# Expert layer: the second product with its two operands exchanged on TensorE

**Trace summary.** How to read it: one execution, slowest core, us unless ns; L and a number is a source line. 1 busy time by engine, 2 the same in 40 slices (tenths; PEclk the granted TensorE clock), 3 DMA queues, 4 the chain that set the end, 5 groups by cost and what they waited for, 6 DMA issues and landing times. The chain is left out here.

```text
span 3743.4 us, 68365 instructions
## 1 busy us (share of the span) xinstructions
PE 3332.3 (89%) x25798; PEld 2463.8 (66%) x25798; DVE 1985.1 (53%) x3691; ACT 1527.4 (41%) x3147; POOL 1502.7 (40%) x1269
## 2 busy tenths in 40 slices
PE   5948989898989899999958999999489999999998
PEld 4923656565656666665634665656378888888887
DVE  5132666666676666665633434444355555555554
ACT  2114646565565555552612554445222222222221
POOL 0002525253435353442512333433445555555554
PEclk9976999999999999997978999999789999999999
DMA  4365355554637373732331001110244445444542
GB/s 164 128 161 164 105 149 139 140 143 142 151 125 174 103 178 100 179 90 64 104 65 39 26 27 44 49 35 35 80 136 125 117 127 132 124 126 110 138 127 64
DMA packets 344613, 414.84 MB, mean 111 GB/s; under 512 B 87208, under 2 KB 307560, under 8 KB 339744
## 3 DMA queue, kind: packets, MB, share of 16 engines
q1 hardware_dynamic: 329248, 382.67, 36.1%
q0 software_dynamic: 15040, 27.80, 4.1%
HBM read 287.09 MB, written 151.95 MB: 117 GB/s over the span
## 5 line engine op out<-in xcount | busy, mean ns | idle before, releaser
L1689 POOL TENSOR_TENSOR wr<-stage,wr 128x768 fp32r<-128x768 f32 x228 | 431.6, 1943 | 447.6 <-DVE wr L1835 447.6
L1741 PE MATMUL pd<-wr,hr 128*128 128x384 f32 x2736 | 518.0, 337 | 10.0 <-DVE yo L1856 9.9
L688 POOL TENSOR_TENSOR pr<-ug,wt 128x768 f32<-128x768 f32 (+5 forms) x192 | 200.2, 1043 | 805.0 <-DMA ug<-us 406.0
L1729 PE MATMUL pu<-xb,wr 128*128 128x512 f32 x2052 | 517.4, 396 | 1.4 <-DVE xb L1848 1.4
L1741 PEld LDWEIGHTS pd<-wr,hr 128*128 128x128 f32 x2736 | 485.2, 188 | 35.0 <-issue 16.9
L1729 PEld LDWEIGHTS pu<-xb,wr 128*128 128x128 f32 x2052 | 379.8, 188 | 72.0 <-DVE xb L1848 1.8
L1781 ACT ACTIVATE hs<-pu,b1e 128x512 f32<-128x512 f32 x228 | 157.3, 690 | 654.2 <-PE pu L1729 654.1
L837 ACT ACTIVATE pt<-ptp 128x512 f32<-128x512 f32 x512 | 274.7, 587 | 358.9 <-PE ptp L582 358.5
L726 DVE CUSTOM_DVE_ANT_0 pr<-ps_s,pr 128x1024 f32<-128x1024 f32 x256 | 313.0, 1225 | 196.2 <-PE ps_s L569 188.0
L1870 DVE CAST hr<-hs 128x512 fp32r<-128x512 f32 x228 | 177.8, 780 | 330.2 <-ACT hs L1781 329.8
L684 POOL TENSOR_TENSOR pr<-ug,wt 128x32 f32<-128x32 f32 (+5 forms) x192 | 200.2, 1043 | 372.7 <-PE rtp L597 370.6
(11 more groups left out here) (228 smaller groups left out, 5459.5 us busy)
## 6 DMA issues: line engine op xcount, KB each, us to landing
stage<-in_w SPq DMA_DIRECT2D x456, 192.0 KB, 2.6
ug<-us SPq DMA_DIRECT2D x1024, 60.0 KB, 2.2
us<-kk SPq DMA_DIRECT2D x96, 480.0 KB, 2.6
xg<-blank SPq DMA_DIRECT2D x132, 196.0 KB, 3.0
tvx<-tve SPq DMA_DIRECT2D x120, 192.0 KB, 3.4
us<-pt SPq DMA_DIRECT2D x32, 480.0 KB, 2.6
xr<-xg SPq DMA_DIRECT2D x19, 784.0 KB, 4.5
qg<-qs SPq DMA_DIRECT2D x128, 96.0 KB, 2.8
```

The source lines that it names most:

```text
L1689: pool.tensor_tensor(wr[:, LO, j % WRING], stage[:, j % SRING], wr[:, HI, j % WRING].bitcast(F32), ALU.subtract).then_inc(w_lo, 1)
L1729: mm = pe.matmul(pu[:, j % RING, :], wr[:, a, j % WRING, c, :], xb[:, i % 2, b, c, :], start=(n == 0), stop=(n == 3 * CT - 1))
L1741: mm = pe.matmul(pd[:, t, 0:C], hr[:, a, j % RING, t * P:(t + 1) * P], wr[:, b, j % WRING, CT:2 * CT, :], start=(q == 0 and n == 0), stop= ...
```

**Timings so far.**

- median of 3 runs: 3744.58 us (3743.62 to 3746.56)
- the profiled execution's own time, and its span: 3745.13 us, 3743.4 us
- expert stage: first and last second-product matmul: 2739.0 and 3725.1 us
- 3200 to 3400 us: PE busy: 198.37 of 200.00 us
- same stretch: DVE, POOL, ACT busy: 114.62, 110.06, 46.95 us
- same stretch: granted TensorE clock: 1.00
- L1729 first product, L1741 second product: 517.4 us (x2052), 518.0 us (x2736)

**Task.**

```python
def _L1_ffn_ref(x, gate_w, gate_b, w1, b1, w2, b2):      # DIM 384, HID 1536, 4 experts, top 2
    probs = jax.nn.softmax(jnp.einsum('bsd,de->bse', x, gate_w) + gate_b, axis=-1)
    ...
    masked = masked / (jnp.sum(masked, axis=-1, keepdims=True) + 1e-09)
    h = jax.nn.gelu(jnp.einsum('bsd,edh->ebsh', x, w1) + b1[:, None, None, :], approximate=False)
    y = jnp.einsum('ebsh,ehd->ebsd', h, w2) + b2[:, None, None, :]
    return jnp.einsum('bse,ebsd->bsd', masked, y)
```

**Modification.** The second product loads w2 and moves 512 columns of the activations, so pd holds channels by tokens: three blocks of nine matmuls in all for each step. At a tile's end ScalarE drains the three blocks into yt and adds the second bias. In steps 2 to 5 of the next tile, TensorE turns one block of 128 tokens a step back (three transposes into py), and in steps 3 to 6 VectorE scales one block a step by the gates into yo. The last tile's drain, turns and scaling stand behind the last step. GpSimd issues the adds to the output at its step 10 instead of 6.

```diff
-        b2g = s.sb("b2g", [P, TT, C])
+        yt = s.sb("yte", [P, CT, TB])
...
-        pd = s.ps("pd", [P, TT, 512])
+        pd = s.ps("pd", [P, CT, 512])
+        py = s.ps("pye", [P, 512])
...
-                    if j >= HT and j % HT == 6:
+                    if j >= HT and j % HT == 10:
                         scatter_add(j // HT - 1)
...
                 def second(j):
                     i, q = divmod(j, HT)
                     pe.wait_ge(h_lo, j + 1)
-                    for t in range(TT):
+                    for c in range(CT):
                         if q == 0 and i >= 1:
-                            pe.wait_ge(summed, TT * (i - 1) + t + 1)
+                            pe.wait_ge(drained, CT * (i - 1) + c + 1)
                         for n, (a, b) in enumerate(PASSES):
-                            mm = pe.matmul(pd[:, t, 0:C], hr[:, a, j % RING, t * P:(t + 1) * P],
-                                           wr[:, b, j % WRING, CT:2 * CT, :],
+                            mm = pe.matmul(pd[:, c, :], wr[:, b, j % WRING, CT + c, :], hr[:, a, j % RING, :],
                                            start=(q == 0 and n == 0), stop=(q == HT - 1 and n == 2))
                     mm.then_inc(down, 1)
...
+                def turn_out(i, t):
+                    pe.wait_ge(drained, CT * (i + 1))
+                    pe.wait_ge(summed, TT * i + t)
+                    for c in range(CT):
+                        mm = pe.matmul(py[:, c * P:(c + 1) * P], yt[:, c, t * P:(t + 1) * P], ident[:], start=True, stop=True,
+                                       is_transpose=True)
+                    mm.then_inc(y_turned, 1)
...
+                    if j >= HT and j < NJ and LAG <= j % HT < LAG + TT:
+                        turn_out(j // HT - 1, j % HT - LAG)
+                for t in range(TT):
+                    turn_out(TILES - 1, t)
...
-                def gate_b2(i, t):
-                    act.wait_ge(gated, 2 * (i + 1))
+                def drain(i):
+                    act.wait_ge(down, HT * (i + 1))
                     if i >= 1:
-                        act.wait_ge(summed, TT * (i - 1) + t + 1)
-                    act.activation(b2g[:, t], b2e[:, i % 2], ACT.Copy, scale=gt[:, i % 2, t:t + 1]).then_inc(b2_gated, 1)
+                        act.wait_ge(y_turned, TT * i)
+                    for c in range(CT):
+                        act.activation(yt[:, c], pd[:, c], ACT.Identity, bias=b2e[:, i % 2, c:c + 1]).then_inc(drained, 1)
...
-                    if 2 <= q < 2 + TT:
-                        gate_b2(i, q - 2)
+                    if i >= 1 and q == LAG - 1:
+                        drain(i - 1)
...
-                def sums(i):
-                    dve.wait_ge(down, HT * (i + 1))
-                    dve.wait_ge(b2_gated, TT * (i + 1))
-                    if i >= 2:
+                def out_rows(i, t):
+                    dve.wait_ge(y_turned, TT * i + t + 1)
+                    if t == 0 and i >= 2:
                         dve.wait_ge(added, 16 * TT * (i - 1))
-                    for t in range(TT):
-                        dve.scalar_tensor_tensor(out=yo[:, i % 2, t], in0=pd[:, t, 0:C], scalar=gt[:, i % 2, t:t + 1],
-                                                 in1=b2g[:, t], op0=ALU.mult, op1=ALU.add).then_inc(summed, 1)
+                    dve.tensor_scalar(yo[:, i % 2, t], py[:, 0:C], gt[:, i % 3, t:t + 1], None, ALU.mult).then_inc(summed, 1)
...
+                    if j + AHEAD < NJ:
+                        split_w(j + AHEAD)
+                    if i >= 1 and LAG < q <= LAG + TT:
+                        out_rows(i - 1, q - LAG - 1)
```

More of the change, by code:

```diff
@@ L1601, in experts @@
         b1e = s.sb("b1e", [P, 2, HT])
-        b2e = s.sb("b2e", [P, 2, C])
-        b2g = s.sb("b2g", [P, TT, C])
+        b2e = s.sb("b2e", [P, 2, CT])
+        yt = s.sb("yte", [P, CT, TB])
         count_i = s.sb("count_i", [P, 32], I32)
@@ L1614, in experts @@
         tile_b = s.sb("tile_b", [P, TILES], I32)
-        gt = s.sb("gt", [P, 2, TT])
+        gt = s.sb("gt", [P, 3, TT])
         gall = s.sb("gall", [P, TT, EXPERTS])
-        ids = s.sb("ids", [P, 2, TT], U32)
+        ids = s.sb("ids", [P, 3, TT], U32)
         pu = s.ps("pu", [P, RING, 512])
-        pd = s.ps("pd", [P, TT, 512])
+        pd = s.ps("pd", [P, CT, 512])
         px = s.ps("px", [P, 512])
+        py = s.ps("pye", [P, 512])
         made = s.sem("made")
@@ L1630, in experts @@
         gated = s.sem("gated")
-        b2_gated = s.sem("b2_gated")
+        drained, y_turned = s.sem("drained"), s.sem("y_turned_e")
         up, gelu = s.sem("up"), s.sem("gelu")
@@ L1652, in load_tile @@
                         sp.wait_ge(gelu, HT * (i - 1))
-                        sp.wait_ge(b2_gated, TT * (i - 1))
+                        sp.wait_ge(drained, CT * (i - 1))
                     sp.dma_start(xr[:, i % 2], xg[bass.ds(b, 1)].rearrange("a (s p) c -> p (a s) c", p=P)).then_inc(xr_in[i % 2], 16)
                     sp.dma_start(b1e[:, i % 2], b1[:, bass.ds(e, 1), :].rearrange("p e m -> p (e m)")).then_inc(b_in[i % 2], 16)
-                    sp.dma_start(b2e[:, i % 2], b2[bass.ds(e, 1), :].broadcast_to([P, C])).then_inc(b_in[i % 2], 16)
+                    sp.dma_start(b2e[:, i % 2], b2[:, bass.ds(e, 1), :].rearrange("p e c -> p (e c)")).then_inc(b_in[i % 2], 16)
                 def load_weights(j):
@@ L1697, in scatter_add @@
                     for t in range(TT):
-                        pool.indirect_dma_start(out, bass.IndirectOffsetOnAxis(ap=ids[:, i % 2, t:t + 1], axis=0),
+                        pool.indirect_dma_start(out, bass.IndirectOffsetOnAxis(ap=ids[:, i % 3, t:t + 1], axis=0),
                                                 yo[:, i % 2, t, :], None, compute_op=ALU.add).then_inc(added, 16)
@@ L1736, in second @@
                     pe.wait_ge(h_lo, j + 1)
-                    for t in range(TT):
+                    for c in range(CT):
                         if q == 0 and i >= 1:
-                            pe.wait_ge(summed, TT * (i - 1) + t + 1)
+                            pe.wait_ge(drained, CT * (i - 1) + c + 1)
                         for n, (a, b) in enumerate(PASSES):
-                            mm = pe.matmul(pd[:, t, 0:C], hr[:, a, j % RING, t * P:(t + 1) * P],
-                                           wr[:, b, j % WRING, CT:2 * CT, :],
+                            mm = pe.matmul(pd[:, c, :], wr[:, b, j % WRING, CT + c, :], hr[:, a, j % RING, :],
                                            start=(q == 0 and n == 0), stop=(q == HT - 1 and n == 2))
                     mm.then_inc(down, 1)
-                pe.wait_ge(listed, 2)
+                def turn_out(i, t):
[5 more added lines that the diff above has]
+                    mm.then_inc(y_turned, 1)
                 for c in range(CT):
@@ L1781, in _ @@
                     act.activation(hs[:, j % RING], pu[:, j % RING, :], ACT.Gelu, bias=b1e[:, i % 2, q:q + 1]).then_inc(gelu, 1)
-                    if 2 <= q < 2 + TT:
-                        gate_b2(i, q - 2)
+                    if i >= 1 and q == LAG - 1:
+                        drain(i - 1)
                     if XTURN <= q < XTURN + CT and i + 1 < TILES:
                         split_x(i + 1, q - XTURN)
+                drain(TILES - 1)
             @block.vector
@@ L1838, in gate_tile @@
                     dve.wait_ge(xr_in[i % 2], 16 * (i // 2 + 1))
-                    if i >= 2:
-                        dve.wait_ge(added, 16 * TT * (i - 1))
-                    dve.tensor_copy(ids[:, i % 2], xr[:, i % 2, :, TOKEN].bitcast(U32)).then_inc(gated, 1)
+                    if i >= 3:
+                        dve.wait_ge(added, 16 * TT * (i - 2))
+                    dve.tensor_copy(ids[:, i % 3], xr[:, i % 2, :, TOKEN].bitcast(U32)).then_inc(gated, 1)
                     step(dve.tensor_tensor(gall[:], xr[:, i % 2, :, GATE:GATE + EXPERTS],
                                            own[:, i:i + 1, :].broadcast_to([P, TT, EXPERTS]), ALU.mult))
-                    dve.tensor_reduce(gt[:, i % 2], gall[:], AX_X, ALU.add).then_inc(gated, 1)
+                    dve.tensor_reduce(gt[:, i % 3], gall[:], AX_X, ALU.add).then_inc(gated, 1)
                 def split_x(i, c):
@@ L1863, in _ @@
                     split_x(0, c)
-                for j in range(NJ + LAG):
+                for j in range(NJ):
                     i, q = divmod(j, HT)
[L1866 to L1882, removed]
+                    dve.wait_ge(gelu, j + 1)
+                    if j >= RING:
+                        dve.wait_ge(down, j - RING + 1)
+                    dve.tensor_copy(hr[:, HI, j % RING], hs[:, j % RING]).then_inc(h_hi, 1)
+                    dve.wait_ge(h_hi, j + 1)
+                    dve.tensor_tensor(hr[:, LO, j % RING], hs[:, j % RING], hr[:, HI, j % RING].bitcast(F32),
+                                      ALU.subtract).then_inc(h_lo, 1)
+                    if j + AHEAD < NJ:
```

(12 more changed lines are left out.)

**Forecast.** TensorE was taken as the bound, busy 198.37 of 200 us in the expert stage. Steps -35, tile ends -15, transposes +25, waits +81 and last tile +4 gave +60 us: 3804 us, range 3780 to 3824.

**After the run.** The kernel now needs 7.1% more time.

The changed kernel takes 4010.05 us (median of 4 runs, 4006.34 to 4013.86) against 3745.12 us before: ratio 1.0708, 95% interval 1.0689 to 1.0726. It is 265 us slower, where +60 was forecast. The profiled execution spans 4007.3 us at a mean granted clock of 0.927 (0.95 before).

A forecast was written before the change was run, and what follows sets the result against it.

The forecast's parts named there:

- shorter steps: TensorE in the expert stage: second product shaped like the first, about 0.15 us less a step, 35 us over 228 steps.
- free tile end: TensorE at a tile's end: no wait for VectorE to clear pd, returning 0.84 us at 18 ends, 15 us.
- transposes: New on TensorE: 76 groups of three, some 0.33 us each, 25 us in all.
- waits at the transposes: TensorE idle some 1.5 us, three times in each of 18 tiles, until VectorE scales the block before: 81 us.
- tail: After the last step: the last tile's drain, turns and scaling in series add about 4 us.
- ScalarE's drains fit under a first product: At a tile's end: ScalarE's three drains fit under the 2 us of the first product before the second.
- nothing gives an idle stretch of TensorE back: Expert stage: the 81 us of idleness stays, as every later step is chained to TensorE.
- strongest way to the other side: Waits at the turns hidden by early scaling or queued matmuls, leaving about 3723 us; chance of faster 0.06.

**Why the prediction was wrong.**

- **The main cause was missed: the guard on a load.** The forecast added up what changes on TensorE (shorter steps, a free tile end, transposes, waits at the transposes, a tail) and put the loads at nothing, without a reason; that term failed. The change replaced the condition under which the sync queue loads the next tile. Before, the queue waited for a gating of the second bias that ScalarE does in steps 2 to 5 of the tile two before, ahead of that tile's last gelu, which the queue waits for anyway; after, it waits for the drain of pd, which comes 11.3 us after the last gelu of that tile. The weights of step 4 are issued behind that load, so they come late at each of 17 tiles: VectorE waits 211.4 us for them in the stage instead of 44.9, and TensorE 84.1 us for activations that lie behind the late weights in VectorE's order. With a third slot for the second bias, and so the guard one tile earlier, and nothing else, the kernel took 3827.57 instead of 4010.05 us: 182.5 of the 265 us. The same kind of wait put alone into the kernel before, for the last second product of the tile two before, took it from 3746.12 to 3938.35 us. The forecast's statement that ScalarE's drains fit under a first product was right for TensorE and said nothing of who else waits for the drain.
- **A second miss was the clock.** The forecast said that nothing gives an idle stretch of TensorE back, and its sum had no term for the clock. Behind idle stretches of 4.5 to 5.7 us it fell to 0.50, and groups of nine matmuls took up to 4.2 instead of 2.2 us. Of the 180.5 us by which the stage shrank with the earlier guard (1240.7 to 1060.2 us from first to last matmul of the second product), 113 us are waits of TensorE (84.1, and 104.0 less 75.1); the 67 us left are mostly the slow groups of each tile, which exceed 2.2 us by 64 us in all. The Trainium skill, "TensorE: Matmul & The Clock Gate", HAM oscillation, describes a kernel in which the wait for a transfer between groups of matmuls brings the clock down anew before each group. The trace agrees, with VectorE standing between the late transfer and TensorE: the clock was 0.82 in one such idle stretch and 0.50 behind it, slow groups follow the stretch at each of 17 tiles, and the clock is 1.00 where the waits are short.
- **The two delays are not simply added.** The late guard costs 182.5 us while the transposes wait for the scaling, and 127.8 us when VectorE scales first in its step (3871.13 with the late guard, 3743.36 with the early one). Some 55 us thus appear only with both together. The traces account for them: the late guard adds 28.9 us to the waits at the transposes in the first case (75.1 to 104.0) and 2.8 us in the second (2.4 to 5.2), and the slow groups exceed 2.2 us by 64 us in the first case and 34 us in the second.
- **The wait at the transposes was right in mechanism, and its size was close.** The forecast was 54 waits of 1.5 us, 81 us, since one buffer is scaled behind the weight split (its rows add up to 1.56 us). With the guard early, a step with a waiting transpose lasted 5.99 us (3201.39 - 3195.40) and one without the wait 4.47, so 1.5 us each; moving the scaling to the start of VectorE's step took the kernel from 3827.57 to 3743.36 us, 84.2 us. With the guard late the same move is worth 138.9 us, which the forecast's chain without a clock does not give.
- **The shorter steps were over-rated.** Nine loads for 512 columns were put at 2.02 us; with both products of that shape a plain step lasts 4.08 us, 2.04 for each, so 0.11 us is saved on 4.19 and not 0.15: 25 us in 228 steps, not 35. The Trainium skill, "TensorE: Matmul & The Clock Gate", Back-to-back issue gap, gives some 216 ns for an isolated matmul of 512 columns at full clock and some 131 ns for each in a stream of weight loads and matmuls; this trace, a stream, has 227 ns (4.08 us over 18), and the measurement decides.
- **The transposes and the tail were under-rated a little.** A group of three costs 0.39 us, not 0.33: 30 us in 76 groups, not 25. The trace before had it already, as three quarters of the 0.53 us of four loads is 0.40. From the last second product to the end the changed order takes 24.0 us (4007.3 - 3983.3) against 18.3 (3743.4 - 3725.1): 5.7 us, not 4.
- **The tile end was right.** No wait on clearing pd is left in any kernel with the new order; 0.84 us at 18 ends, 15 us.
- Put together, with what was measured: -25 -15 +30 +84 +6 = +80 us for what the forecast spoke of, as the kernel with the early guard shows (+81.5 us), and +182.5 us for the late guard, its effect on the clock included.
- **The forecast's strongest way to the other side**, that hiding the waits at the transposes would leave 3723 us, fails by its sizes. With the guard early and the scaling first in VectorE's step, those waits are gone and the kernel takes 3743.36 us, no gain over before (ratio 0.9998, interval 0.9989 to 1.0008). What the shorter steps and the free tile end return (40 us) is spent on transposes and tail (36 us).

**What to carry to other kernels.**

When a change moves the last read of a buffer, read every wait that stands for that buffer, on the queue that issues loads above all: compare the time at which the queue comes to it with the time at which the new event fires, and ask what is issued behind it. A guard on a tiny buffer can hold the main stream; a third slot of it gave back 182 us here. Issuing the weights ahead of the tile's load is another way out; no run here tried it. And an engine that works in order passes a late input on to work that needs nothing of it, so a wait of VectorE before a weight split, once it is longer than the slack, becomes a wait of TensorE for activations: 211.4 us of the one brought 84.1 us of the other, 20.5 us brought none.

**What the runs showed of the hardware.**

- **With the guard early, three idle stretches of TensorE of 1.3 us in each tile, some 6 us apart, left the clock at 1.00; one of 4.6 us in the changed kernel took it to 0.50.** With an idle stretch of 4.6 to 5.7 us alone (late guard, scaling first) the group behind it took 3.7 to 4.2 us and the next 2.3 to 3.0. With a second stretch of 2.9 to 3.4 us behind that group, the second group took 3.3 to 4.2 us as well. Longer idleness alone does not do this: in the kernel before with the added wait, some 10 us of idleness left the second group at 2.2 to 3.3 us.
- **VectorE's subtraction of two SBUF operands stands still while GpSimd's subtraction runs.** It takes 0.69 us in plain steps and 2.17 us when it starts behind GpSimd's (3202.04 against 3201.75 us, GpSimd's ending at 3203.66), which made VectorE's catching up slow: some 3.0 us a step. The Trainium skill, "SBUF — State Buffer", SBUF: two separate sides, says that a VectorE operation with two SBUF inputs and a GpSimd operation that reads SBUF take a shared pair of ports as an exclusive lock; the trace agrees. The scaling, which reads PSUM, kept its 0.61 us beside GpSimd.
